# One bias product for three in an expert kernel, and another order of TensorE's first products

**Trace summary.** The page is one execution under the profiler, slowest core; times in us unless marked ns, Lnnn a source line. Parts: engine busy times, 40 slices in busy tenths (PEclk is TensorE's granted clock), DMA queues, the critical chain, the costliest instruction groups (busy, mean ns, idle before and its releaser), DMA issues.

```text
span 495.9 us, 6531 instructions
## 1 busy us (share of the span) xinstructions
PE 436.7 (88%) x1682; PEld 246.8 (50%) x1682; DVE 426.5 (86%) x821; ACT 384.2 (77%) x647; POOL 369.1 (74%) x419
## 2 busy tenths in 40 slices
PE   3708676779999999999999999999999899998996
PEld 2306563455445644565445654654465446544552
DVE  2379999999999999999999999998999999664453
ACT  4397787689978997899879987899799966366532
POOL 3636989996999789987999699969997999511000
PEclk9957988899999999999999999999999999999999
DMA  6184578665444645475446535554555542000000
GB/s 193 48 305 130 208 234 304 218 200 181 163 134 164 204 153 168 153 226 177 144 154 198 190 129 184 199 164 159 159 167 166 184 151 93 22 1 0 22 0 21
DMA packets 32328, 75.24 MB, mean 152 GB/s; under 512 B 3268, under 2 KB 15508, under 8 KB 32292
## 3 DMA queue, kind: packets, MB, share of 16 engines
q1 hardware_dynamic: 31916, 74.81, 46.1%
q10 hardware_dynamic: 376, 0.03, 0.1%
HBM read 72.16 MB, written 2.62 MB: 151 GB/s over the span
## 4 chain that ended last, share of the span: by engine, by line
PE 50%; ACT 17%; issue 13%; DVE 11%; POOL 7%; DMA 1%; ACTq 0%; DVEq 0%; POOLq 0%
PE y_bank L968 13%; ACT decay L697 5%; PE misc L895 5%; DVE h_s L1185 4%; PE r_bank L956 4%; PE p_bank L936 3%; DVE in_bank L1174 3%; PE x_bank L882 3%; PE p_bank L944 3%; PE p_bank L940 3%; PE p_bank L937 3%; PE p_bank L946 3%; PE p_bank L945 3%; ACT L639 2%; POOL acc L558 2%
## 5 line engine op out<-in xcount | busy, mean ns | idle before, releaser
L968 PE MATMUL y_bank<-work,w_sb 128*128 128x512 f32 (+1 forms) x208 | 113.1, 633 | 1.9 <-ACT v L776 1.9
L571 POOL TENSOR_TENSOR acc<-acc,hc 128x512 f32<-128x512 f32 x77 | 98.6, 1281 | 6.0
L567 POOL TENSOR_TENSOR hc<-h_s,c_all 128x512 f32<-128x512 f32 x77 | 98.6, 1281 | 4.9 <-DVE h_s L1185 4.9
L705 ACT ACTIVATE work<-p_bank,vec 128x512 f32<-128x512 f32 (+1 forms) x104 | 70.6, 679 | 32.2 <-PE p_bank L940 32.2
L1174 DVE TENSOR_TENSOR in_bank<-u_bank,b_all 128x512 f32<-128x512 f32 x128 | 88.5, 691 | 1.8
L1194 DVE SCALAR_TENSOR_TENSOR work<-p_bank,vec,work 128x512 f32<-128x512 f32 (+1 forms) x104 | 76.6, 737 | 12.6 <-ACT work L705 12.2
L1185 DVE TENSOR_TENSOR_SCAN h_s<-decay,carry,in_bank 128x512 f32<-128x512 f32 x64 | 81.7, 1277 | 1.2
L697 ACT ACTIVATE decay<-dt_sb,a_neg 128x512 f32<-128x512 f32 x128 | 82.1, 713 | 0.3
L1185 DVE TENSOR_TENSOR_SCAN h_s<-decay,in_bank 128x512 f32<-128x512 f32 x64 | 77.9, 1217 | 1.2
L721 ACT ACTIVATE work<-work 128x512 f32<-128x512 f32 (+1 forms) x104 | 62.2, 626 | 15.9 <-DVE work L1194 6.3
L558 POOL TENSOR_TENSOR acc<-h_s,c_all 128x512 f32<-128x512 f32 x51 | 65.4, 1283 | 6.7 <-DVE h_s L1185 6.7
(11 more groups left out here) (160 smaller groups left out, 672.9 us busy)
## 6 DMA issues: line engine op xcount, KB each, us to landing
b_all<-bc_scratch SPq DMA_DIRECT2D x64, 512.0 KB, 4.8
c_all<-bc_scratch SPq DMA_DIRECT2D x64, 512.0 KB, 4.0
x_sb<-in_L_attn_x_dram SPq DMA_DIRECT2D x8, 256.0 KB, 3.1
out_dram<-v SPq DMA_DIRECT2D x8, 256.0 KB, 2.4
work<-in_L_ffn_w_dram SPq DMA_DIRECT2D x2, 704.0 KB, 5.2
w_sb<-in_L_ffn_w_dram SPq DMA_DIRECT2D x1, 704.0 KB, 8.9
bc_scratch<-bc_rows SPq DMA_DIRECT2D x8, 64.0 KB, 2.8
decay<-in_L_wmod_dram SPq DMA_DIRECT2D x1, 384.0 KB, 4.2
```

The costliest lines, as they stand in the source:

```text
L567: pool.tensor_tensor(hc[:, t % 2, :], h, c_all[:, slot(k, n), :], ALU.mult).then_inc(cmul, 1)
L571: pool.tensor_tensor(a, a, hc[:, t % 2, :], ALU.add).then_inc(acc_step, 1)
L705: act.activation(u3[0:m, g % 2, :], p3_bank[0:m, :], ACT.Identity, bias=vec[0:m, B3 + j:B3 + j + 1])\
L968: pe.matmul(y_bank[:, :], w2_sb[0:m, j, :], hg[0:m, slot_of(k, q), :], start=first, stop=last)\
```

**Starting point.**

- median of 3 runs: 500.57 us (498.69 to 501.19)
- the profiled execution: time, span: 497.7 us, 495.9 us
- TensorE busy (PE): 436.7 us, 88% of the span
- VectorE (DVE): 426.5 us, 86%
- ScalarE (ACT): 384.2 us, 77%
- GpSimd (POOL): 369.1 us, 74%
- TensorE busy in 0 to 39 us of the span: 13.7 us
- TensorE, VectorE busy in 120 to 200 us: 78.0 us, 77.1 us
- TensorE, VectorE busy in 400 to 450 us: 50.0 us, 38.7 us

**Computes.**

```python
mod = (_silu(c) @ wmod).reshape(4, 6, 1, -1)          # sa, ca, ga, sb, cb, gb
h = layernorm(x) * (1 + ca) + sa
xc = silu(conv1d(h, conv_w) + conv_b)                  # 4 taps, each feature by itself
dt = softplus(xc @ x_proj_dt_w.T @ dt_proj_w.T + dt_proj_b)
# scan over 1024 tokens, 16 states of each of 128 features
h_s = exp(dt * A) * h_s + dt * (xc @ B_proj_w.T) * xc;  y = sum(h_s * (xc @ C_proj_w.T)) + D_param * xc
x = x + ga * y
h = layernorm(x) * (1 + cb) + sb
rw = zeros(T, 8); rw[top 2 of softmax(h @ gate_w.T) + gate_b] = their softmax scores
oe = silu((h @ w1 + b1) * (h @ w3 + b3)) @ w2 + b2     # for each of 8 experts, hidden width 176
x = x + gb * (sum_e rw[:, e] * oe[:, e] + shared_expert(h))
```

**Change tried.** b2's three parts now lie below each other in one tile of 96 rows, in blocks of 32 (24 in use, 8 zero): block 0 holds the high part three times, block 1 the middle one, block 2 the low one. The router's weights are written in the same shape, their 24 rows three times with gaps of eight. One product over 96 rows takes the place of three over 24. The products of `weight` read the first 24 rows. b2 is loaded nine times for three, the two tiles are set to zero by GpSimd at the start, and `split_b2` has two more copies. On TensorE, six warming products stand at the start and two ahead of the first transposes; the second mod product moves ahead of them too, and the step-size product of chunk 0 goes before its B/C projection.

```diff
+ROWS = 32
+BLOCKS = 3 * ROWS
-        b2_rows = sb("b2_rows", [3 * E, P])
-        b2_rest = sb("b2_rest", [3 * E, P])
-        b2_part = sb("b2_part", [3 * E, 3, P], BF16)
+        b2_rows = sb("b2_rows", [BLOCKS, P])
+        b2_rest = sb("b2_rest", [BLOCKS, P])
+        b2_high = sb("b2_high", [BLOCKS, 2, P], BF16)
+        b2_part = sb("b2_part", [BLOCKS, P], BF16)
-        rw_part = sb("rw_part", [P, SUB, 3, E], BF16)
-        rw_t = sb("rw_t", [3 * E, 2, CH], BF16)
+        rw_part = sb("rw_part", [P, SUB, 3, ROWS // E, E], BF16)
+        rw_t = sb("rw_t", [BLOCKS, 2, CH], BF16)
...
# sync
+            sp.wait_ge(rows_set, 1)
             rows(gateb_sb[:, :], one(gate_b).broadcast_to([P, E]), ab_in)
-            for g in range(3):
-                rows(b2_rows[E * g:E * g + E, :], b2, ab_in)
+            for a in range(3):
+                for g in range(3):
+                    rows(b2_rows[ROWS * a + E * g:ROWS * a + E * g + E, :], b2, ab_in)
...
# gpsimd, behind its first memsets
+            pool.memset(b2_rows[:, :], 0.0).then_inc(rows_set, 1)
+            pool.memset(rw_part[:, :, :, :, :], 0.0).then_inc(rows_set, 1)
...
# scalar, route_out
-                    act.activation(rw_t[:, k % 2, :], r_bank[0:3 * E, :], ACT.Copy).then_inc(rwt_ready, 1)
+                    act.activation(rw_t[:, k % 2, :], r_bank[0:BLOCKS, :], ACT.Copy).then_inc(rwt_ready, 1)
...
# tensor, prologue
+            def warm(times):
+                for _ in range(times):
+                    pe.matmul(r_bank[:, 0:P], ident[:, :], ident[:, :], start=True, stop=True)
             pe.wait_ge(id_set, 1)
+            warm(6)
             pe.wait_ge(cond_ready, 1)
...
             pe.transpose(p3_bank[0:R, 0:P], dt_rows[:, :], ident[:, :]).then_inc(dtT, 1)
+            pe.wait_ge(mods_ready, 1)
+            for j in range(2, 6):
+                mm = pe.matmul(p1_bank[:, NB * j:NB * j + NB], wmod_sb[:, j * P:(j + 1) * P], cond_t[:, :],
+                               start=True, stop=True)
+            mm.then_inc(mod_ps, 1)
+            warm(2)
...
             pe.transpose(x2_bank[:, 0:32], vec_rows[:, :], ident[0:32, 0:32]).then_inc(vecT, 1)
-            for j in range(2, 6):
-                mm = pe.matmul(p1_bank[:, NB * j:NB * j + NB], wmod_sb[:, j * P:(j + 1) * P], cond_t[:, :],
-                               start=True, stop=True)
-            mm.then_inc(mod_ps, 1)
             convolve(0, 0, TAPS)
-            bc_proj(0)
             pe.wait_ge(stepw_ready, 1)
             step_sizes(0)
+            bc_proj(0)
...
# tensor, experts
-                pe.matmul(r_bank[:, :], sel_expert[:, j * P:(j + 1) * P], rw_t[:, k % 2, :], start=True, stop=True)\
+                pe.matmul(r_bank[:, :], sel_expert[:, j * P:(j + 1) * P], rw_t[0:3 * E, k % 2, :], start=True, stop=True)\
...
-                        mm = pe.matmul(r_bank[0:3 * E, s * P:(s + 1) * P],
-                                       rw_part[:, s, :, :].rearrange("p a e -> p (a e)"), ident_b[:, :],
+                        mm = pe.matmul(r_bank[0:BLOCKS, s * P:(s + 1) * P],
+                                       rw_part[:, s, :, :, :].rearrange("p b a e -> p (b a e)"), ident_b[:, :],
...
-                    for a in range(3):
-                        pe.matmul(y_bank[:, :], b2_part[:, a, :], rw_t[:, k % 2, :], start=False, stop=False)
+                    pe.matmul(y_bank[:, :], b2_part[:, :], rw_t[:, k % 2, :], start=False, stop=False)
...
# vector, split_b2
-                dve.tensor_copy(b2_part[:, 0, :], b2_rows[:, :]).then_inc(b2_a, 1)
+                dve.tensor_copy(b2_high[:, 0, :], b2_rows[:, :]).then_inc(b2_a, 1)
+                dve.tensor_copy(b2_part[0:ROWS, :], b2_rows[0:ROWS, :])
...
-                dve.tensor_copy(b2_part[:, 1, :], b2_rest[:, :]).then_inc(b2_c, 1)
+                dve.tensor_copy(b2_high[:, 1, :], b2_rest[:, :]).then_inc(b2_c, 1)
+                dve.tensor_copy(b2_part[ROWS:2 * ROWS, :], b2_rest[ROWS:2 * ROWS, :])
...
# vector, router_6 and router_7: each write goes to three blocks
-                dve.tensor_copy(rw_part[:, :, 0, :], rw).then_inc(rwh_ready, 1)
+                dve.tensor_copy(rw_part[:, :, :, 0, :], rw.unsqueeze(2).broadcast_to([P, SUB, 3, E])).then_inc(rwh_ready, 1)
```

More of the change, by code:

```diff
@@ L355, in adaln_kernel @@
         x2_tok = x2_bank[:, :].rearrange("p (s d) -> p s d", s=SUB)
-        names = """vz unit_set halo_set half_set ones_set id_set idb_set selp sel_in pad_set
+        names = """vz unit_set halo_set half_set ones_set id_set idb_set selp sel_in pad_set rows_set
         cond_in wm_in pr_in al_in dt_in wr_in w_in w2_in ab_in
@@ L370, in adaln_kernel @@
         S = {n: sem(n) for n in names.split()}
-        (vz, unit_set, halo_set, half_set, ones_set, id_set, idb_set, selp, sel_in, pad_set,
+        (vz, unit_set, halo_set, half_set, ones_set, id_set, idb_set, selp, sel_in, pad_set, rows_set,
          cond_in, wm_in, pr_in, al_in, dt_in, wr_in, w_in, w2_in, ab_in,
@@ L1156, in split_b2 @@
             def split_b2():
-                dve.wait_ge(ab_in, 16 * 4)
-                dve.tensor_copy(b2_part[:, 0, :], b2_rows[:, :]).then_inc(b2_a, 1)
+                dve.wait_ge(ab_in, 16 * 10)
+                dve.wait_ge(rows_set, 2)
+                dve.tensor_copy(b2_high[:, 0, :], b2_rows[:, :]).then_inc(b2_a, 1)
+                dve.tensor_copy(b2_part[0:ROWS, :], b2_rows[0:ROWS, :])
                 dve.wait_ge(b2_a, 1)
-                dve.tensor_tensor(b2_rest[:, :], b2_rows[:, :], b2_part[:, 0, :], ALU.subtract).then_inc(b2_b, 1)
+                dve.tensor_tensor(b2_rest[:, :], b2_rows[:, :], b2_high[:, 0, :], ALU.subtract).then_inc(b2_b, 1)
                 dve.wait_ge(b2_b, 1)
-                dve.tensor_copy(b2_part[:, 1, :], b2_rest[:, :]).then_inc(b2_c, 1)
+                dve.tensor_copy(b2_high[:, 1, :], b2_rest[:, :]).then_inc(b2_c, 1)
+                dve.tensor_copy(b2_part[ROWS:2 * ROWS, :], b2_rest[ROWS:2 * ROWS, :])
                 dve.wait_ge(b2_c, 1)
-                dve.tensor_tensor(b2_part[:, 2, :], b2_rest[:, :], b2_part[:, 1, :], ALU.subtract)\
+                dve.tensor_tensor(b2_part[2 * ROWS:, :], b2_rest[2 * ROWS:, :], b2_high[2 * ROWS:, 1, :], ALU.subtract)\
                    .then_inc(b2_ready, 1)
@@ L1244, in router_6 @@
                 dve.wait_ge(rw_ready, k + 1)
-                dve.tensor_copy(rw_part[:, :, 0, :], rw).then_inc(rwh_ready, 1)
+                dve.tensor_copy(rw_part[:, :, :, 0, :], rw.unsqueeze(2).broadcast_to([P, SUB, 3, E])).then_inc(rwh_ready, 1)
                 dve.wait_ge(rwh_ready, k + 1)
-                dve.tensor_tensor(rw_rest, rw, rw_part[:, :, 0, :], ALU.subtract).then_inc(rwr_ready, 1)
+                dve.tensor_tensor(rw_rest, rw, rw_part[:, :, 0, 0, :], ALU.subtract).then_inc(rwr_ready, 1)
             def router_7(k):
                 dve.wait_ge(rwr_ready, k + 1)
-                dve.tensor_copy(rw_part[:, :, 1, :], rw_rest).then_inc(rwm_ready, 1)
+                dve.tensor_copy(rw_part[:, :, :, 1, :], rw_rest.unsqueeze(2).broadcast_to([P, SUB, 3, E])).then_inc(rwm_ready, 1)
                 dve.wait_ge(rwm_ready, k + 1)
-                dve.tensor_tensor(rw_part[:, :, 2, :], rw_rest, rw_part[:, :, 1, :], ALU.subtract)\
+                dve.tensor_tensor(rw_part[:, :, :, 2, :], rw_rest.unsqueeze(2).broadcast_to([P, SUB, 3, E]),
+                                  rw_part[:, :, :, 1, :], ALU.subtract)\
                    .then_inc(r3_ready, 1)
```

**Outcome.** The edit cost 0.53% of the run time.

The changed kernel took 501.41 us (median of 20 runs, 499.96 to 502.74). The kernel before, in 20 runs, took 498.35 us (496.44 to 501.19); the 500.57 us known ahead was the median of three of them. The ratio is 1.0053, 95% interval 1.0036 to 1.0070: the change made the kernel slower, and the time lies outside the predicted range.

A forecast was written before the change was run, and what follows sets the result against it. The prediction took the start to be bound by one chain and the expert steps by TensorE and VectorE, both nearly always busy. Its terms, 2.4 - 1.2 + 2.2 - 0.9 = 2.5 us off 500.57, gave 498.0 us, range 495.2 to 500.8.

The forecast's parts named there:

- the two copies: In split_b2 on VectorE: two added copies, judged by a neighbour's 1.37 us while GpSimd multiplied, cost 1.2 us.
- The convolution's earlier start: At the start on TensorE: with the second mod product moved ahead of the transposes, the convolution begins 1.4 us earlier.
- Faster passes from the warming products: At the start on TensorE: warming products bring forward some faster convolution passes, 1.6 us counted of 2.4 possible.
- The eviction that comes onto the chain: At the start on ScalarE: evicting bc_rows before z_abs now waits for the second product, putting 0.57 us on the chain.
- The merged bias product: In the expert steps: one bias product for three saves 3.5 us of TensorE over eight chunks, 2.2 counted.
- The router writes: In the expert steps on VectorE: threefold-wide writes cost 0.1 us more on most, half on the path, 0.8 to 1.0 back.
- The other side: Whole kernel: slow passes, dear copies, savings ending in waits, late rows store; ends near 503.5 us; slower, chance 0.08.

**Why the prediction was wrong.**

I forecast 498.0 us from 500.57, 2.5 us less, with a chance of 0.08 for slower by over 0.5%. The kernel became 0.53% slower, 2.6 us by that ratio, so the change was missed by about 5 us. The base was off too: 500.57 us was the median of three runs, and 20 runs gave 498.35.

**The main cause.** `split_b2`, a one-time cut of b2 into three parts on VectorE, got two small copies more, and with them its last operation came to stand beside a 3.5 us subtraction on GpSimd (`w_lo`, the low part of an expert weight). That operation took 3.56 us instead of 1.38, the whole of `split_b2` 7.9 us instead of 4.4. The scan behind it starts 3.6 us later, of which 0.8 is given back soon after. With the copies taken out, and with them the high and middle parts of b2, the kernel took 498.2 us, a ratio of 0.9999 to the kernel before. With all the work kept and `split_b2` only moved four half-steps earlier (a chunk has 32) it took 497.2 us, ratio 0.9991. And the kernel before with three dummy copies at the same places, which push its last subtraction beside `w_lo` too, took 500.4 us, ratio 1.0052 against the change's 1.0053.

**The step that failed.** I saw the two copies, saw that their neighbour took 1.37 us while GpSimd multiplied, and counted 1.2 us back. I priced the copies by themselves. The row behind them was in the trace: the 3.60 us `w_lo` subtraction began at 47.58 us, 0.2 us before `split_b2` ended at 47.76. Anything that delayed the last operation past that start would pay the long instruction and not the short. The term was 1.2 us and measured 3.6, with 0.8 given back. Where the last operation stays ahead of `w_lo`, two copies cost nothing: the kernel before with two dummy copies took 498.1 us, ratio 0.9994.

**The convolution's earlier start: right.** I estimated 1.4 us. It started 1.8 us sooner (12.10 for 13.88), and about 1.4 us earlier than before in three other kernels with this prologue. The ScalarE operation behind it started 1.2 us sooner, as 0.6 us went into longer passes.

**Faster passes from the warming products: wrong.** I counted 1.6 us. The eight passes took 6.64 us against 6.08. Over all profiles they took 5.55 to 6.64 us in four kernels with the warming products and 5.54 to 6.11 in four without, so nothing of the 1.6 us shows. In two of the four the mod passes ahead became short (eight in 1.25 us for 1.87) and the granted clock was then 0.50, or 1.2 GHz, from 8 to 18 us. In the other two neither happened. That clock does not account for the slow convolution by itself, as one pass took 1061 ns at the median with 0.50 granted and also with 1.00 granted, in the kernel before. Nor do the gaps in TensorE's work ahead of the fall explain the fall by themselves (0.6 and 0.7 us here), as gaps of 0.6 and 0.8 us stood in the two kernels without it. What sets the passes' time there stays open.

**The eviction that comes onto the chain: right.** ScalarE still copies out the B/C rows ahead of its first step-size operation, and the B/C product now comes second. I counted 0.57 us against the change; ScalarE waited 0.64 us for that product, and 1.22 us of lead became 0.65. In all the start gave 0.7 us in the profile where I had 2.4, and 0.75 us on average over four kernels with the new prologue and four with the old. The single profiles differ by as much: with the old prologue and three dummy copies the first scan started at 30.49 us, as early as the changed kernel's 30.43. The prologue change alone gave a ratio of 0.9990, interval 0.9971 to 1.0010.

**The merged bias product: mechanism right, size half.** I counted 2.2 of 3.5 us. Each of the eight chunks does save 0.43 us of TensorE. While scans run, TensorE has it back as a wait for VectorE: in chunk 7 one wait grew from 0.37 to 1.02 us. From the scan of chunk 1 to that of chunk 7, the last, the changed kernel fell 0.5 us further behind, router writes included. Only behind the last scan, where TensorE sets the pace, did two products give 0.5 us each. That is about 1.0 us and not 2.2, and one profile of four kept it: without the copies the kernel gained 1.0 us between the last scan and the end, while three other kernels with the merged product lost 0.6 to 0.7 us there, each with a stretch of granted clock 0.5.

**The router writes: small, as said.** I put 0.1 us more on most of 24 writes, half of it on the path; it was 0.07 each, or 1.6 us of VectorE in all. How much of that reached the path was not measured by itself.

**The other side.** As the strongest way to a slower kernel I had named slow passes, copies as dear as their neighbour and savings that end in waits. Each came in part, and a first scan held up by the later load of the rows did not. None of them is the operation behind the copies beside `w_lo`.

**What stays open.** In the changed kernel's profile the granted clock falls to 0.5 in 390 to 397 us and 462 to 465 us, which cost 1.4 and 1.6 us there. Three of the four profiled kernels with the merged product have such a stretch between 390 and 470 us. The fourth has none there, nor has any of the four with three products. The longer wait of 1.02 us ahead of the first fall is not enough to bring it: three other kernels with the merged product have the same waits (1.02 and 1.33 us) at the same place, and there the clock stayed at 1.0. The mean clock of the 20 runs of the changed kernel is 0.940 to 0.964, in runs of the kernel before 0.953 to 0.969, and the two of those with 0.953 took over 501 us. So that the merged product brings the late falls is not shown, and how much of the 1.0 us from it they take back wasn't settled. The loss doesn't need them: the kernel with three dummy copies had 0.962 to 0.969 and lost as much, and the changed kernel without the copies had 0.956 to 0.969 and lost nothing.

**What to carry to other kernels.**

A small VectorE operation that needs what a GpSimd instruction holds costs what is left of that instruction. Put such operations where GpSimd is idle (six took 1.3 us there, 7.9 us beside it), and before adding one, look at the next GpSimd instruction behind the row and not only at the present neighbour. A saving on one of two engines in lockstep is worth its size only in the stage where that engine alone is busy. For warming products, read the duration of the passes that are to gain, and in more than one profile: here it was 5.55 to 6.64 us with them and 5.54 to 6.11 without, and the granted clock alone did not tell which.

**What the hardware showed that was not expected.**

- Two dummy copies in the kernel before cost nothing and three cost 0.5%. The second got in 0.08 us ahead of GpSimd's multiply and took 0.21 us; the third missed it and took 1.28, and the operation behind it 3.63.
- The copy of the changed kernel that starts at row 32, behind a cast that starts at row 0, began 0.03 us after the cast's end, and did so too where GpSimd was idle. A dummy copy in the kernel before, with both at row 0, began 0.07 us before it and got in ahead of GpSimd. The difference of 0.1 us is all that lay between 0.21 and 1.31 us.
- TensorE's granted clock fell to 0.5 at 390.1 us in the changed kernel, within the second of two idle stretches of 1.02 and 1.34 us. Three other kernels had idle stretches of 1.02 and 1.33 us at the same place, and in them it stayed at 1.0.
- The convolution's passes took 1061 ns at the median with a granted clock of 0.50 and also with one of 1.00 at the same place of the kernel before. At 45 us, with 1.00 granted, all eight took 3.70 us.
